# Sort codes shared by two engines, block writes held, and normalised rows written into PSUM

## The edit

The sort's odd groups have their codes made by DVE (one multiplication over both codes, in a layout with the 7 columns innermost), the even groups by ACT as before. POOL's 56 block writes wait until the last router product. In the last stage ACT writes the normalised rows into the PSUM half banks and TensorE adds the mix product onto them; the identity product is gone, and four products with zeros open the banks.

```diff
@@ ACT, graph stage @@
                 def give_codes(sg):
-                    b = sg % 2
-                    act.wait_ge(slots_made, 2 * sg + 2)
+                    act.wait_ge(slots_made, sg // 2 + 1)
...
-                            last = act.activation(codes[b][:, c, k, :], slots_[b][:, c, :], ACT.Copy,
+                            last = act.activation(codes_c[:, c, k, :], slots_c[:, c, :], ACT.Copy,
                                                   scale=code_f[k][:, at:at + 1])
-                    last.then_inc(sort_in, 1)
+                    last.then_inc(codes_made, 1)
...
-                        if o is not None and o % 3 == 1:
+                        if o is not None and o % 6 == 1:
                             give_codes(o // 3)
@@ DVE, sort_step @@
-                    elif step == 1:
+                    elif step == 1 and sg % 2 == 0:
...
+                    elif step == 1:
+                        for k in range(2):
+                            V.add(dve.tensor_copy(code_16[:, k, :], code_f[k][:, at]))
+                        V.add(dve.tensor_tensor(slots_n, iota_c[:, 0:SLOTS_S, :],
+                                                slot_16[:, at].unsqueeze(1).to_broadcast([P, SLOTS_S, GS]), ALU.is_equal))
+                    elif sg % 2:
+                        V.settle()
+                        dve.tensor_tensor(codes_n, slots_n.unsqueeze(1).to_broadcast([P, 2, SLOTS_S, GS]),
+                                          code_16.unsqueeze(2).to_broadcast([P, 2, SLOTS_S, GS]), ALU.mult
+                                          ).then_inc(sort_in, 1)
@@ TensorE, sort_matmuls @@
-                    pe.wait_ge(sort_in, sg + 1)
+                    pe.wait_ge(lanes_made, sg + 1)
+                    pe.wait_ge(sort_in if sg % 2 else codes_made, sg // 2 + 1)
...
-                                         codes[sg % 2][:, c, :, :].rearrange("p k n -> p (k n)"),
+                                         codes_n.rearrange("p k n c -> p (k n) c")[:, :, c] if sg % 2 else
+                                         codes_c[:, c, :, :].rearrange("p k n -> p (k n)"),
@@ POOL, router stage @@
                 pool.wait_ge(blocks_in, 1)
+                pool.wait_ge(lg_ps, LOOPS)
@@ ACT, last stage @@
-                def plain(c):
+                def keep_mix(c):
                     if c >= 2:
                         act.wait_ge(b2_ps, c - 1)
+                    act.wait_ge(pick_ps, c + 1)
+                    act.copy(mix_t[c % 2][0:MIX, :], ps[0:MIX, 0:B * P]).then_inc(pick_done, 1)
+
+                def plain(c):
+                    act.wait_ge(banks_done, 4)
+                    if c:
+                        act.wait_ge(y_sum, (c - 1) * 2 * B + B)
                     for n, i in enumerate(group_tiles(c)):
-                        last = act.activation(xn7[c % 2][:, n * D:(n + 1) * D], xres[:, i * D:(i + 1) * D], ACT.Identity,
+                        last = act.activation(half(4, n), xres[:, i * D:(i + 1) * D], ACT.Identity,
                                               bias=nmr[:, i:i + 1], scale=rstd[:, i:i + 1])
                     last.then_inc(xn_done, 1)
...
                 plain(0)
-                plain(1)
+                keep_mix(0)
                 for c in range(LOOPS):
+                    if c + 1 < LOOPS:
+                        keep_mix(c + 1)
+                        plain(c + 1)
...
-                    if c + 2 < LOOPS:
-                        plain(c + 2)
@@ TensorE, last stage @@
+                for b in range(4, 8):
+                    pe.matmul(bank(b), zeros, xres[:, 0:512], start=True, stop=True).then_inc(banks_done, 1)
...
-                    if c:
-                        pe.wait_ge(y_sum, (c - 1) * 2 * B + B)
                     for n in range(B):
-                        pe.matmul(half(4, n), ident, xn7[c % 2][:, n * D:(n + 1) * D], start=True, stop=False)
                         last = pe.matmul(half(4, n), mix_t[c % 2][0:MIX, n * P:(n + 1) * P], b2_s[0:MIX, :],
-                                         start=False, stop=True)
+                                         start=False, stop=True, skip_group_check=True)
```

More of the change, by code:

```diff
@@ L52 @@
 PER_PART = CS // GS
+assert SORT_GROUPS % 2 == 0
 assert PER_PART * GS == CS
@@ L442, in gps_two_layers @@
              "rden_wide rden_ps qn_done mix_ps mix_add x_back").split())
-        slots_made = sem("slots_made")
+        lanes_made, slots_made, codes_made = (sem(n) for n in "lanes_made slots_made codes_made".split())
         edges_ready, hot_done, gnn_ps, gnn_add = (sem(n) for n in (
@@ L471, in gps_two_layers @@
         iota_n = take(SLOTS_S // 2).bitcast(F16)
-        codes = [take(SLOTS_S * GS).bitcast(F16).rearrange("p (c k n) -> p c k n", c=GS, k=2) for _ in range(2)]
+        codes_c = take(SLOTS_S * GS).bitcast(F16).rearrange("p (c k n) -> p c k n", c=GS, k=2)
+        codes_n = take(SLOTS_S * GS).bitcast(F16).rearrange("p (k n c) -> p k n c", k=2, c=GS)
         iota_c = take(P * GS // 2).bitcast(F16).rearrange("p (n c) -> p n c", c=GS)
@@ L503, in gps_two_layers @@
         tot_s, base_s, step_s = (take(PARTS_S * T) for _ in range(3))
-        slots_ = [a[:, 0:SLOTS_S * GS // 2].bitcast(F16).rearrange("p (c n) -> p c n", c=GS) for a in (tot_s, base_s)]
+        slots_c = tot_s[:, 0:SLOTS_S * GS // 2].bitcast(F16).rearrange("p (c n) -> p c n", c=GS)
+        slots_n = base_s[:, 0:SLOTS_S * GS // 2].bitcast(F16).rearrange("p (n c) -> p n c", c=GS)
+        code_16 = step_s[:, 0:GS].bitcast(F16).rearrange("p (k c) -> p k c", k=2)
         bproj_b = arena[:, ACC - D:ACC]
@@ L968, in sort_step @@
                         dve.tensor_tensor(hot_pos[sg % 2], iota_c, lane_16[:, at].unsqueeze(1).to_broadcast([P, P, GS]),
-                                          ALU.is_equal).then_inc(slots_made, 1)
-                    elif step == 1:
+                                          ALU.is_equal).then_inc(lanes_made, 1)
+                    elif step == 1 and sg % 2 == 0:
                         if sg >= 2:
-                            dve.wait_ge(sort_in, sg - 1)
-                        dve.tensor_tensor(slots_[sg % 2], iota_n.unsqueeze(1).to_broadcast([P, GS, SLOTS_S]),
+                            dve.wait_ge(codes_made, sg // 2)
+                        dve.tensor_tensor(slots_c, iota_n.unsqueeze(1).to_broadcast([P, GS, SLOTS_S]),
                                           slot_16[:, at].unsqueeze(2).to_broadcast([P, GS, SLOTS_S]), ALU.is_equal
                                           ).then_inc(slots_made, 1)
+                    elif step == 1:
[8 more added lines that the diff above has]
+                                          ).then_inc(sort_in, 1)
                 def side_work(g, u):
@@ L1570, in _ @@
                     b = g % 2
-                    pe.wait_ge(sort_in, SORT_GROUPS + g + 1)
+                    pe.wait_ge(sort_in, SORT_GROUPS // 2 + g + 1)
                     pe.wait_ge(sort_hi, g + 1)
@@ L2452, in _ @@
                     b = g % 2
-                    pe.wait_ge(sort_in, SORT_BEFORE + g + 1)
+                    pe.wait_ge(sort_in, SORT_GROUPS // 2 + SORT0 + g + 1)
                     pe.wait_ge(sort_hi, SORT0 + g + 1)
@@ L2592, in gps_two_layers @@
         got_y = [[take(B * D) for _ in range(K1)] for _ in range(2)]
-        xn7 = [take(B * D) for _ in range(2)]
         y7 = [take(B * D) for _ in range(2)]
@@ L2600, in gps_two_layers @@
         back_in = [sem(f"back{b}_in") for b in range(2)]
-        (ld_o, b2_ps, y_sum, yn_done, out_done, out_st) = (
-            sem(n) for n in "ld_o b2_ps y_sum yn_done out_done out_st".split())
+        (ld_o, b2_ps, y_sum, yn_done, out_done, out_st, banks_done) = (
+            sem(n) for n in "ld_o b2_ps y_sum yn_done out_done out_st banks_done".split())
         ROOTS1 = ROOTS + LOOPS
@@ L2646, in _ @@
             def _(act):
-                def plain(c):
+                def keep_mix(c):
                     if c >= 2:
                         act.wait_ge(b2_ps, c - 1)
+                    act.wait_ge(pick_ps, c + 1)
[4 more added lines that the diff above has]
+                        act.wait_ge(y_sum, (c - 1) * 2 * B + B)
                     for n, i in enumerate(group_tiles(c)):
-                        last = act.activation(xn7[c % 2][:, n * D:(n + 1) * D], xres[:, i * D:(i + 1) * D], ACT.Identity,
+                        last = act.activation(half(4, n), xres[:, i * D:(i + 1) * D], ACT.Identity,
                                               bias=nmr[:, i:i + 1], scale=rstd[:, i:i + 1])
                     last.then_inc(xn_done, 1)
-                    act.wait_ge(pick_ps, c + 1)
-                    act.copy(mix_t[c % 2][0:MIX, :], ps[0:MIX, 0:B * P]).then_inc(pick_done, 1)
                 act.wait_ge(nmr_done, 3 * LOOPS + 1)
                 plain(0)
-                plain(1)
+                keep_mix(0)
                 for c in range(LOOPS):
+                    if c + 1 < LOOPS:
+                        keep_mix(c + 1)
```

(1 more changed line is left out.)

## The program it belongs to

```python
def reference(x, src, dst, edge_weight, ...):
    xn = _layernorm(x, axis=-1)
    x = x + _L0_gnn_ref(xn, src, dst, edge_weight, ...) + _L0_mix_ref(xn[None], ...)[0]
    x = x + _L0_ffn_ref(_layernorm(x, axis=-1)[None], ...)[0]     # router: top 1 of 32 experts
    xn = _layernorm(x, axis=-1)
    x = x + _L1_gnn_ref(xn, ..., src, dst) + _L1_mix_ref(xn[None], ...)[0]
    x = x + _L1_ffn_ref(_layernorm(x, axis=-1)[None], ...)[0]     # top 2 of 16 experts
    return x

def _L1_ffn_ref(x, ...):
    ...
    moe = jnp.sum(topk_w[..., None] * sel, axis=2)
    y = x + moe
    mu = jnp.mean(y, axis=-1, keepdims=True)
    var = jnp.var(y, axis=-1, keepdims=True)
    return (y - mu) / jnp.sqrt(var + EPS) * gamma + beta
```

## Where the time went without the edit

| what | before |
|---|---|
| median of 3 runs | 3786.78 us (3785.22 to 3788.41) |
| the profiled execution | 3780.89 us, span 3779.2 us |
| busy in the span | TensorE 71%, DVE 68%, ACT 37%, POOL 59% |
| L1424 writes, 56 of them | first issue at 1373.81 us, the last at 1454.89 us, for 0.96 us |
| next stage, first instruction of SyncE | 1460.73 us |
| last DVE instruction of the router stage (L1535) | 1451.47 us |
| L2651, ACT, 7 rows of 128x256 | 3.54 us together |
| L2756, TensorE, two matmul instructions | 1.22 us |
| last stage, first pass of DVE (L2687) | begins at 3635.30 us |

### Profiler output for the unedited kernel

The page is one execution under the profiler, slowest core; times in us unless marked ns, Lnnn a source line. Parts: engine busy times, 40 slices in busy tenths (PEclk is TensorE's granted clock), DMA queues, the critical chain, the costliest instruction groups (busy, mean ns, idle before and its releaser), DMA issues. The chain is left out here.

```text
span 3779.2 us, 47816 instructions
## 1 busy us (share of the span) xinstructions
PE 2700.0 (71%) x12954; PEld 2040.8 (54%) x12954; DVE 2584.2 (68%) x5957; ACT 1388.6 (37%) x4196; POOL 2241.8 (59%) x2155
## 2 busy tenths in 40 slices
PE   4577667777777555746777777777777456999986
PEld 4444444456666454636545545545544354999942
DVE  5468888799999876566766666666666666444446
ACT  6881000079999521134211111111111133333333
POOL 0477777777777437550777777777777202655500
PEclk8788777799999856877887777787777666999955
DMA  5333333334344243731333333333334641222233
GB/s 151 105 106 95 88 88 89 95 110 115 115 115 114 79 99 101 155 100 49 97 102 102 102 103 103 103 102 102 102 101 101 114 143 62 71 72 72 69 105 116
DMA packets 204008, 379.37 MB, mean 100 GB/s; under 512 B 48926, under 2 KB 131873, under 8 KB 203619
## 3 DMA queue, kind: packets, MB, share of 16 engines
q0 software_dynamic: 102192, 279.12, 27.4%
q1 hardware_dynamic: 101556, 97.19, 8.2%
HBM read 314.12 MB, written 62.05 MB: 100 GB/s over the span
## 5 line engine op out<-in xcount | busy, mean ns | idle before, releaser
L524 POOL DMA_INDIRECT arena<-h_table,arena x1712 | 1787.0, 1044 | 626.9 <-issue 491.4
L538 DVE TENSOR_TENSOR arena<-arena,ps 128x260 f32 (+1 forms) x1712 | 716.3, 418 | 257.8 <-PE ps L1206 119.6
L2163 PE MATMUL ps<-arena 128*128 128x260 f32 x1760 | 662.8, 523 | 171.4 <-DVE arena L538 93.7
L1206 PE MATMUL ps<-arena 128*128 128x256 f32 x1664 | 504.7, 424 | 178.3 <-DVE arena L874 97.0
L2163 PEld LDWEIGHTS ps<-arena 128*128 128x128 f32 x1760 | 415.6, 258 | 322.2 <-DVE arena L538 169.9
L1206 PEld LDWEIGHTS ps<-arena 128*128 128x128 f32 x1664 | 315.5, 209 | 295.7 <-DVE arena L874 195.8
L707 ACT ACTIVATE arena<-arena 128x112 f16<-128x112 f16 x1568 | 444.8, 378 | 17.7 <-DVE arena L973 17.6
L2016 ACT ACTIVATE arena<-arena 128x32 f32<-128x32 f32 x110 | 25.8, 235 | 929.1 <-DVE arena L2079 929.1
L874 DVE TENSOR_SCALAR arena<-arena 128x128 f32<-128x128 f32 x832 | 288.9, 348 | 0.4
L2489 POOL DMA_INDIRECT arena<-xn_table,arena x114 | 124.3, 1091 | 247.8 <-POOLq L2220 211.6
L2090 DVE TENSOR_TENSOR arena<-arena 128x1024 f32<-128x1024 f32 x220 | 267.9, 1218 | 2.1 <-ACT arena L2016 2.1
(11 more groups left out here) (517 smaller groups left out, 4551.3 us busy)
## 6 DMA issues: line engine op xcount, KB each, us to landing
arena<-h_table,arena POOLq DMA_INDIRECT x1712, 3.0
arena<-in_L_ffn_w SPq DMA_DIRECT2D x32, 512.0 KB, 7.3
xn_table<-arena SPq DMA_DIRECT2D x14, 896.0 KB, 4.1
slot_out<-arena SPq DMA_DIRECT2D x21, 512.0 KB, 3.7
arena<-y_rows SPq DMA_DIRECT2D x12, 896.0 KB, 9.3
h_table<-arena SPq DMA_DIRECT2D x7, 924.0 KB, 4.2
h_table<-arena SPq DMA_DIRECT2D x7, 896.0 KB, 4.2
arena<-in_x SPq DMA_DIRECT2D x48, 128.0 KB
```

The lines of the kernel that those rows point to most:

```text
L524: pool.indirect_dma_start(slot[:, 0:width], None, table, bass.IndirectOffsetOnAxis(ap=idx, axis=0)).then_inc(done, 16)
L538: dve.tensor_tensor(to, to, bank(b, width), ALU.add).then_inc(gnn_add, 1)
L1206: pe.matmul(bank(n % V0_BANKS, D), hot_w[:, g % 2, u, :], rows[:, n % RING, :], start=True, stop=True).then_inc(gnn_ps, 1)
L2163: pe.matmul(bank(4 + u % GNN1_BANKS, ACC_W), hot[:, b, u, :], rows[r][:, u, 0:ACC_W], start=True, stop=True).then_inc(gnn_ps, 1)
```

## Measured

New time over old: 1.0088, so slower.

The changed kernel takes 3820.68 us (median of 7 runs, 3809.58 to 3832.1), beside 3788.12 us for the kernel before on the same chips (8 runs). The ratio is 1.0088 with a 95% interval of 1.0073 to 1.0103: about 33 us slower. The profiled execution took 3819.56 us with a span of 3817.8 us, 38.6 us more than the span before.

A forecast was written before the change was run, and what follows sets the result against it. The prediction took POOL's gathers to pace the sort before and DVE after the change. It summed +40 (sort), +16 (held writes) and -31 us (last stage) to +25, put at +22: 3809 us, range 3774 to 3836 us.

The forecast's parts named there:

- sort part: In the sort: DVE's added work is 56 us, some 15 us fit into its waits, so about 40 us more.
- held writes: The 56 block writes are the last work of their stage, so the next stage begins about 16 us later.
- last stage: Six intervals between groups save 23 us and the first pass begins some 8 us earlier: 31 us less.
- the sum of the sort: In the sort: DVE spends about 1.0 us more for each odd group, 56 us over 56 pairs, partly within waits.
- How DVE's work slows the sort: In the sort: DVE waited for others only 10.4 us of 350, so with the added work it sets the pace.
- relieving ACT frees nothing: In the sort: POOL's gathers set the pace and visits do not wait for ACT, so halving its codes gains nothing.
- The sizes of DVE's new instructions: For an odd group of the sort: comparison about 0.6 us, multiplication about 1.15, two copies and a settle about 0.2.
- the three terms: A last-stage group: DVE's pass 2.8 us, ACT's seven rows 3.5, seven products 8.1; put at 14.7 us instead of 19.16.

## Afterwards

### Why the prediction was right in direction and where its terms were off

The prediction was 3809 us, with a range of 3774 to 3836 us; 3820.68 us was measured, +33 us where +22 was forecast. The change has three parts. The sort part was forecast at +40 us and came out 12 us larger, with one cause missed and the other acting by another way than forecast; the held writes came out 4 us larger; the last stage gave back 7 us more. That the total is off by only 11 us is in part luck, as the last stage's miss went against the other two.

- **The main cause of the slower time is the sort part**, in which DVE instead of ACT makes the codes of the odd groups and TensorE reads them in the new layout: alone it made the kernel 52 us slower (ratio 1.0135). I had put it at +40 us from DVE's time only. Two causes act in it. DVE's work for an odd group rose from 0.97 to 1.95 us; one more multiplication on DVE with everything else as before cost 32 us. And the products over codes in the new layout read every 7th f16 value, so seven of them took 2.60 us instead of 0.87; taking half of those reads away from the sort part alone gave 18 us back. The two need not add up exactly, and how the 52 us divides between them is not settled further.
- **The step that failed** is the sum of the sort, which counted the products as unchanged. The diff showed the new read pattern and I priced only the DVE side of the new layout. TensorE's busy time rose from 274.76 to 312.38 us in 350 us for 25 visits fewer. The Trainium skill says in "SBUF — State Buffer", section "Door 1: The DMA port swizzle", that SBUF is read in lines of 16 bytes, with full speed only for at least two hits in a line. The trace agrees: a step of 14 bytes puts nearly every value on a line of its own, and the products took 3 times as long.
- **How DVE's work slows the sort** was also forecast otherwise: DVE would be full and set the pace. The trace of the changed kernel has DVE busy for 318.38 us of the stretch, where it was 320.21 us, and still waiting for TensorE's sums (16.2 us, before 10.4); POOL still issues one gather after the other, with 22.5 us of waits for TensorE in the whole graph stage instead of 17.4. What grew is the gathers themselves: the same 832 took 920.1 us instead of 880.2, which is 39.9 of the 54.5 us by which the stage grew. Of the rest, 5.1 us are those waits, 3.2 us POOL's issuing, and about 5.6 us more passed between the last gather and the stage's end.
- **That relieving ACT frees nothing** was right. ACT's busy time fell from 338.88 to 171.99 us in 350 us, and the gathers came every 1.43 us instead of 1.30.
- **The sizes of DVE's new instructions** were right: 1.08 us for the multiplication (estimated 1.15), 0.62 for the comparison (0.6), 0.25 for the copies. But DVE's own share came out smaller than the 40 us: with slightly more DVE time than in the change, 32 us.
- **The held writes** were forecast at +16 us and are +20 us in the trace; without the hold the changed kernel's ratio fell by 0.0055, 21 us. The mechanism held: those writes end their stage. The term was too small because the router products ended 109.4 us after the start of their stage, in place of 106.4 us, and the first write came 0.8 us behind them.
- **The last stage** was forecast at -31 us and gave -38 us. The first pass came 7.7 us earlier within the shift of 76.6 us that the last write of the stage before it shows (forecast 8). The six distances from the first pass to the last took 84.8 us together, where six of 19.16 us are 115.0. All but the first, of 12.9 us, were about 14.35 us, below the 14.7 to 15.3 us of the forecast. The forecast took them as a chain of DVE's pass (2.8 us), ACT's rows (3.5 us) and seven products (8.1 us), which add up to 14.4 and not 14.7 us. In the trace the mix products take only 6.31 us on their own, not the 8.1 us read off while they alternated with the identity products, and DVE now goes from one group's work to the next pass without a recorded wait, busy for 79.28 of 84.8 us. TensorE's products of the last group ended at 3788.83 us and DVE's pass over them began at 3788.91, so TensorE is hardly ahead of DVE either. That the three terms come close to the measured distance is therefore luck: DVE's own work, which the forecast left out, takes the same time.

Why a busier DVE slows a walk that POOL paces can be read from the changed kernel's timeline. DVE's comparisons and multiplications on f16 come first, POOL's gathers after:

```profile
868.36 1.08 DVE L986 TENSOR_TENSOR arena<-arena 128x1568 f16<-128x1568 f16 x1
...
870.02 0.68 DVE L971 TENSOR_TENSOR arena<-arena 128x896 f16<-128x896 f16 x1
...
871.62 0.97 DVE L976 TENSOR_TENSOR arena<-arena 128x784 f16<-128x784 f16 x1
```

```profile
868.98 1.28 POOL L528 DMA_INDIRECT arena<-h_table,arena  x1 [0.30 <-issue]
870.56 0.96 POOL L528 DMA_INDIRECT arena<-h_table,arena  x1 [0.30 <-issue]
871.83 1.57 POOL L528 DMA_INDIRECT arena<-h_table,arena  x1 [0.30 <-issue]
```

The first gather began during the multiplication, which ended at 869.44 us, and ended 0.82 us after that. The second began only 0.14 us before the end of a comparison and took 0.96 us. The third began behind a comparison's start and ended 0.81 us after the comparison's end at 872.59 us. It is so throughout 850 to 1200 us: the 129 gathers that began during one of these f16 instructions took 1.22 us on the mean, the other 116 took 0.96; the only five of these over 1.1 us were still running when a multiplication began. In the kernel before, 93 of 270 began during one and took 1.08 us on the mean, the others 0.95. When DVE's multiplication was made to take 7.63 us, by writes that lay apart, a gather that began during it took as long, up to 7.7 us. The Trainium skill says in "SBUF — State Buffer", section "Who interferes with whom", that a DVE instruction with two SBUF inputs and a GpSimd instruction that reads SBUF exclude each other. The trace agrees: the gathers of 1.28 and 1.57 us began during such instructions and ended 0.82 and 0.81 us behind them.

What stays open is how much of DVE's share would be left without this exclusion. Four one-input instructions of the same total time on DVE cost 25 us where the multiplication cost 32, the intervals overlap, and the gathers grew in both kernels, by 20.1 and 42.2 us over the stage.

### What to carry to other kernels

An engine that is 97% busy is worth relieving only if something that sets the pace waits for it; here ACT was full and only side work waited. When work moves to another engine for the sake of a layout, price the layout at every reader and writer: the same values cost TensorE 3 times, ACT's copies over 1.6 times on the mean with half of them so written, and DVE's multiplication 7 times as much once they lay apart. An idle share is no reserve for an engine that works in order: TensorE idled 21% of the stretch, but of 106 us of products put between a wait and the visits behind it, 84 us were passed on. And where one engine paces the walk, look at whether its own instructions grew longer, and not only at its waits: here POOL waited hardly more, and its gathers took 39.9 us more.

### What the runs showed of the hardware that was not expected

- A gather issued by POOL during one of DVE's f16 comparisons or multiplications with both inputs in SBUF was held up: in the changed kernel's stretch of 350 us, 87 of the 129 that began so took over 1.1 us, and each of these ended 0.81 to 0.83 us after the end of the instruction; the 39 that overlapped with none took 0.95 us on the mean.
- f16 operands read with a step of 14 bytes: seven TensorE products of 224 columns took 2.60 us instead of 0.87, and at 112 columns still 1.41 us.
- ACT is as sensitive: with half of its scaled copies of 112 values writing with that step, the mean rose from 378 to 626 ns; with half of them reading with it, to 420 ns.
- DVE's f16 multiplication of 1568 elements took 1.08 us with the innermost values written next to each other and 7.63 us with writes 448 bytes apart, 4.9 ns for each element. No trace here shows which part of the pattern costs it.
